# TensorE's order in an attention step: the turns of queries, keys, context and normalised rows grouped differently, and ScalarE's squares reordered

## What was changed

On TensorE, the turn of the twice-normed rows (`xn2`) moves from behind projection 2 to just ahead of the turn of the first half of the probabilities. The turn of the keys (j = 0) moves up to follow the turn of the next tile's x and context, ahead of the logits and of the second half of the values, and lands in bank 4 of `work` instead of in `turn`. The turn of the first queries goes ahead of the output projection, whose first two parts now follow each other, and the turns of the second and third queries follow each other behind them. On ScalarE, the squares of query groups 2 and 3 move ahead of the copies of the twice-normed rows, and those of query group 4 to between the two copies of turned probabilities.

```diff
@@ ScalarE, step
                 if has(t, 0):
                     squares(t, 1)
+                if has(t, 0):
+                    squares(t, 2)
+                    squares(t, 3)
                 if has(t, -2):
...
                     act.activation(x2_h[:, p, :, :], turned, ACT.Copy).then_inc(x2_high, 1)
-                if has(t, 0):
-                    squares(t, 2)
                 if has(t, -1):
                     probs_high(t, 0)
                 if has(t, 0):
-                    squares(t, 3)
+                    squares(t, 4)
                 if has(t, -1):
                     probs_high(t, 1)
-                if has(t, 0):
-                    squares(t, 4)
...
-                    act.activation(kt_h[:, :, :], turn[:, 0, :].rearrange("p (h n) -> p h n", h=NKV),
+                    act.activation(kt_h[:, :, :], work[:, 4, :].rearrange("p (h n) -> p h n", h=NKV),
...
-                                       turn[:, 1 - j % 2, :].rearrange("p (h b n) -> p b h n", h=4, b=2),
+                                       turn[:, j % 2, :].rearrange("p (h b n) -> p b h n", h=4, b=2),
@@ VectorE: q_low and the low part of the keys read the same banks (turn[j % 2], work[4])
@@ TensorE
                 if j == 0:
                     pe.wait_ge(x_split, t + 1)
-                    wait_for(pe, proj_taken, t * 6)
+                    wait_for(pe, qk_split, t * 5)
...
             def turn_heads(j):
                 col = QF if j == 0 else (j - 1) * BANK
-                bank = j % 2
+                bank = work[:, 4, :] if j == 0 else turn[:, (j - 1) % 2, :]
...
             def turn_probs(t, u):
-                pe.wait_ge(qk_split, t * 5 + (u + 4))
                 pe.wait_ge(probs_ready, t * 2 + (u + 1))
...
             def turn_qk(t, j):
-                if j == 1:
-                    if has(t, 1):
-                        pe.wait_ge(x_split, t + 2)
-                if j > 1:
+                if j == 0:
+                    pe.wait_ge(proj_taken, t * 6 + 6)
+                if j == 2 and has(t, 1):
+                    pe.wait_ge(x_split, t + 2)
+                if j > 2:
                     pe.wait_ge(qk_split, t * 5 + (j - 1))
...
                 for j in range(6):
+                    if j == 5 and has(t, -2):
+                        pe.wait_ge(xn2_ready, t - 1)
+                        for kc in range(KC):
+                            ins_ = pe.transpose(yb[:, C + kc * P:C + kc * P + P], xn2[:, p, kc * P:kc * P + P], ident[:, :])
+                        ins_.then_inc(x2_turned, 1)
                     if j == 5 and has(t, -1):
                         turn_probs(t - 1, 0)
                     if has(t, 0):
                         project(t, j)
-                    if j == 2 and has(t, -2):
-                        pe.wait_ge(xn2_ready, t - 1)
-                        for kc in range(KC):
-                            ins_ = pe.transpose(yb[:, C + kc * P:C + kc * P + P], xn2[:, p, kc * P:kc * P + P], ident[:, :])
-                        ins_.then_inc(x2_turned, 1)
...
                         turn_tile(np_, t + 1)
+                    if u == 1 and has(t, 0):
+                        turn_qk(t, 0)
                     if u == 1 and has(t, -2):
...
-                for g in range(NKV):
-                    if has(t, 0):
-                        turn_qk(t, g)
-                    if g == 3 and has(t, 0):
-                        turn_qk(t, 4)
-                        scores(t, 0)
-                    if has(t, -1):
-                        output_heads(t - 1, g)
+                if has(t, 0):
+                    turn_qk(t, 1)
+                if has(t, -1):
+                    output_heads(t - 1, 0)
+                    output_heads(t - 1, 1)
+                if has(t, 0):
+                    turn_qk(t, 2)
+                    turn_qk(t, 3)
+                if has(t, -1):
+                    output_heads(t - 1, 2)
+                if has(t, 0):
+                    turn_qk(t, 4)
+                    scores(t, 0)
+                if has(t, -1):
+                    output_heads(t - 1, 3)
```

More of the change, by code:

```diff
@@ L652, in step @@
                     dve.wait_ge(qk_high, t * 5 + 1)
-                    dve.scalar_tensor_tensor(kt_l[:, :, :], turn[:, 0, :].rearrange("p (h n) -> p h n", h=NKV),
+                    dve.scalar_tensor_tensor(kt_l[:, :, :], work[:, 4, :].rearrange("p (h n) -> p h n", h=NKV),
                                              w_small[:, 7:8], kt_h[:, :, :], ALU.mult, ALU.subtract
@@ L719, in turn_heads @@
                 col = QF if j == 0 else (j - 1) * BANK
-                bank = j % 2
+                bank = work[:, 4, :] if j == 0 else turn[:, (j - 1) % 2, :]
                 for i in range(4):
-                    ins_ = pe.transpose(turn[:, bank, i * P:i * P + P], qk[:, col + i * HD:col + (i + 1) * HD],
-                                        ident[:, :])
+                    ins_ = pe.transpose(bank[:, i * P:i * P + P], qk[:, col + i * HD:col + (i + 1) * HD], ident[:, :])
                 ins_.then_inc(qk_turned, 1)
```

## The computation

```
x = x + tanh(g_xattn) * attention(layernorm(x), ctx)
  q = (layernorm(x) @ Wq + bq)     16 heads of 128, then rmsnorm with qn_w
  k, v = ctx @ Wk + bk, ctx @ Wv + bv    4 heads of 128, k with rmsnorm by kn_w
  probs = softmax(q k^T / sqrt(128) + mask)     each kv head serves 4 query heads
  attention = (probs @ v) @ Wo
x = x + tanh(g_ffn) * ffn(layernorm(x))    8 experts, the 2 best per token, and one shared
```

## The kernel as it stood

| | us |
|---|---|
| median of 3 runs | 1182.36 (1180.46 to 1183.92) |
| profiled execution, its own time | 1183.13 |
| span of its trace | 1181.4 |
| PE busy in the span | 1087.7 (92%) |
| DVE, POOL, ACT busy in the span | 827.3, 685.6, 681.4 |
| PE busy from 40 to 690 us (attention steps), in three stretches | 241.57 of 250, 245.79 of 250, 147.24 of 150 |
| granted PE clock in those stretches | 1.00 |
| PE idle ahead of the output projection (L62), waiting for VectorE's low part, 40 to 690 us | 11.2 in 29 waits |

### One profiled run, no edit

One profiled execution on the slowest core, in us unless ns is written; L12 is line 12 of the kernel. 1 busy time (PEld: TensorE's weight loads), 2 busy tenths in 40 slices (PEclk: granted clock), 3 DMA queues, 4 the chain that ended last, 5 costly groups with the idle time before them and its releaser, 6 DMA issues. The chain is left out here.

```text
span 1181.4 us, 27436 instructions
## 1 busy us (share of the span) xinstructions
PE 1087.7 (92%) x8498; PEld 962.2 (81%) x8499; DVE 827.3 (70%) x1718; ACT 681.4 (58%) x2324; POOL 685.6 (58%) x881
## 2 busy tenths in 40 slices
PE   4799999999999999999999999669999799999982
PEld 3688888888888888888888888558778799998872
DVE  5878878878878887887887887447544366654564
ACT  5667766776775776776677677232333255554220
POOL 4577777776777777777778677220676000001775
PEclk9899999999999999999999999779999899999996
DMA  8011211111121121121111111082676444443385
GB/s 298 23 44 46 73 48 46 60 59 46 50 69 46 41 78 41 46 76 43 46 59 60 46 41 43 27 269 73 208 226 224 155 130 126 140 125 107 113 269 171
DMA packets 104160, 114.77 MB, mean 97 GB/s; under 512 B 10153, under 2 KB 91442, under 8 KB 103730
## 3 DMA queue, kind: packets, MB, share of 16 engines
q1 hardware_dynamic: 89074, 86.84, 23.3%
q0 software_dynamic: 6144, 16.79, 4.2%
q10 hardware_dynamic: 8896, 10.55, 2.9%
HBM read 63.29 MB, written 50.86 MB: 97 GB/s over the span
## 5 line engine op out<-in xcount | busy, mean ns | idle before, releaser
L399 ACT ACTIVATE sq_junk<-qk 128x128 bf16<-128x128 f32 x640 | 188.5, 298 | 57.2 <-DVE qk L541 57.0
L1180 POOL DMA_INDIRECT ex_all<-sorted_y,slot x64 | 67.0, 1047 | 186.8 <-DMA sorted_y<-raw_p 167.6
L343 POOL TENSOR_TENSOR rnorm<-meansq,neg_half 128x4 f32<-128x4 f32 x160 | 161.7, 1011 | 12.5
L62 PE MATMUL yb<-wo_h,ot_h 128*128 128x256 f32 x512 | 155.1, 303 | 12.4 <-DVE ot_l L648 12.4
L528 DVE TENSOR_TENSOR qt_l<-turn,qt_h 128x512 f16<-128x512 f32 x128 | 85.6, 689 | 89.8 <-ACT qt_h L489 89.8
L64 PE MATMUL yb<-wo_h,ot_l 128*128 128x256 f32 x512 | 144.6, 282 | 0.0
L63 PE MATMUL yb<-wo_l,ot_h 128*128 128x256 f32 x512 | 144.1, 282 | 0.0
L348 POOL TENSOR_TENSOR qk<-qk,rnorm 128x512 f32<-128x512 f32 x128 | 133.4, 1042 | 10.1
L325 POOL TENSOR_TENSOR probs<-probs,row_max 128x512 f32<-128x512 f32 x64 | 69.0, 1078 | 98.6 <-DVE row_max L565 98.6
L399 ACT ACTIVATION_READ_ACCUMULATOR sq_junk<-qk 128x1 f32 x640 | 121.1, 189 | 0.0
L541 DVE TENSOR_TENSOR qk<-work,bias 128x512 f32<-128x512 f32 x160 | 105.9, 679 | 17.7 <-PE work L64 17.7
(11 more groups left out here) (214 smaller groups left out, 3494.4 us busy)
## 6 DMA issues: line engine op xcount, KB each, us to landing
sorted_x<-zeros SPq DMA_DIRECT2D x32, 288.0 KB, 2.7
raw_p<-sorted_x SPq DMA_DIRECT2D x36, 256.0 KB, 2.7
sorted_y<-raw_p SPq DMA_DIRECT2D x36, 256.0 KB, 2.2
xt<-in_x_dram SPq DMA_DIRECT2D x32, 128.0 KB, 2.1
ct<-in_ctx_dram SPq DMA_DIRECT2D x32, 128.0 KB, 2.2
xr<-in_x_dram SPq DMA_DIRECT2D x32, 128.0 KB, 2.0
x_scratch<-x SPq DMA_DIRECT2D x32, 128.0 KB, 1.7
x_scratch<-xn SPq DMA_DIRECT2D x32, 128.0 KB, 1.8
```

The costliest lines, as they stand in the source:

```text
L62: eng.matmul(out, stat_hi, mov_hi, start=first, stop=False)
L343: pool.tensor_tensor(rnorm[:, s], meansq[:, s], neg_half[:, s], ALU.pow).then_inc(rn_ready, 1)
L399: ins_ = act.activation(sq_junk[:, col:col + HD], qk[:, col:col + HD], ACT.Square, scale=1.0 / QK_GAIN, accum_out=sumsq[:, 4 * j + h:4 * j ...
L1180: pool.indirect_dma_start(picked[:, t, s, :], None, sorted_y, bass.IndirectOffsetOnAxis(ap=slot[:, s, t:t + 1], axis=0)).then_inc(y_in[n], 16)
```

## Measured

Slower: a run takes 1.2% more time than it did.

The changed kernel takes 1196.88 us (median of 4 runs, 1195.31 to 1197.87) against 1181.98 us for the kernel before on the same chip: a ratio of 1.0124, with a 95% interval of 1.0105 to 1.0143. It is slower by about 15 us. The span of the profiled execution is 1194.8 us.

A forecast was written before the change was run, and what follows sets the result against it. TensorE and the ScalarE-VectorE chain were taken to bound the 22.6 us step together; 0.9 us saved against a 0.8 us later start left 0.1 to 0.2 us a step, 3 to 6 us in all: 1177 us, range 1160 to 1191.

The forecast's parts named there:

- the first copy would come some 1.1 us later: ScalarE, attention step: group 3's squares, about 1.2 us, ahead of the first copy of the probabilities delay it some 1.1 us.
- TensorE would stop ahead of the values for VectorE's low part: Attention step: VectorE's low part waits for the later first copy of the probabilities, so TensorE should stop ahead of the values.
- the output projection would begin about 0.8 us later: TensorE, attention step: the later copy, through VectorE's low part, should start the output projection about 0.8 us later.
- from its start to the last query turn the new order needs some 0.9 us less: TensorE, from output projection start: two turns taken from between and that turn alone ahead of the scores save 0.9 us.
- 0.1 to 0.2 more: Attention step: the ring's net gain of 0.1 to 0.2 us, over about 31 steps 3 to 6 us.
- the old wait ahead of the projection: TensorE's one regular wait, 0.43 us, for VectorE's low part of the attention output; the first queries' turn, 0.35 us, fills it.
- 0.7 to 0.8 us if nothing else binds: TensorE's saving per step: 0.2 us for each of two removed stretches of turns, plus 0.35 us from the filled wait.
- The way to the other side: Last query turn still waits for VectorE's low parts, later start isn't won back: 0.4 us a step, 1195 us in all.
- the chance for slower (0.21): Whole kernel: chance 0.21 of slower by over 0.3%, beside 0.52 for faster by over 0.3% and 0.27 for within 0.3%.

## Afterwards

### Why the prediction was wrong

The main cause of the loss: ScalarE now takes the squares of query group 3 ahead of its first copy of the turned probabilities. That copy starts 1.07 us later in each step, VectorE's low part waits for it, and TensorE waits 0.92 us ahead of its products with the values. The output projection begins 0.77 us later, and the rest of the step returns only 0.27 of it, so each step is 0.50 us longer. With these squares put back and all of TensorE's new order kept, the kernel took 1184.29 us (ratio 1.0010, 0.9999 to 1.0021) instead of 1196.88 (1.0124); with the new order of squares alone in the kernel before, it took 1203.74 us (1.0176). Both directions agree.

Right, in mechanism and size: that the first copy would come some 1.1 us later (1.07), that TensorE would stop ahead of the values for VectorE's low part (0.92 us), and that the output projection would begin about 0.8 us later (0.77). The Trainium skill, in "PSUM — Partial Sum Buffer", section "Engine vs sequencer instructions", says that ScalarE's queue is strictly first in, first out; the trace agrees: the bank with the probabilities was turned by about 325.5 us, and its copy started at 326.70 us, right behind the squares and copies listed ahead of it.

The step that failed: "from its start to the last query turn the new order needs some 0.9 us less" (from the start of the output projection), which was to return the delay of 0.8 us and 0.1 to 0.2 more. From the start of the output projection to the scores the kernel before took 6.10 us and the changed one 5.99: it returned 0.11 us. Another 0.16 us came back behind it, because one group's low part, and not two, now stands between the scores and VectorE's taking of them (1.44 us instead of 1.60). Two errors are in that term.

- It was too large even without any wait. Only one group of turns leaves that stretch. Two parts of the projection in a row (2.94 us), two groups of turns (0.79 without a wait), one part (1.50) and one group (0.44) are 5.67 us, 0.43 less than 6.10, not 0.9. Even with the 0.16 us behind it, that is less than the 0.77, so the step would still have been longer. With the wait named next taken away, by ScalarE's copy of the values put later, the stretch took 5.65 us and the kernel 1187.20 (ratio 1.0037): still over the kernel before.
- It left out what the turn of query group 3 waits for. That group alone is scaled by ScalarE, behind GpSimd's power and behind the copies that stand ahead of it in ScalarE's list. In the old order 1.5 us of products stood between the turns of groups 2 and 3; turned right behind group 2, it comes before its input. The eight turns held TensorE for 1.11 us, and for 0.79 with that copy of the values put later.

The same wait is why TensorE's new order brought nothing even with the squares put back: TensorE came to this turn earlier in the step, GpSimd's power didn't (it ended 12.75 us after the first square, and 12.52 in the changed kernel), and the wait grew to 0.52 us. With the squares put back and this one turn returned to its place behind the third part of the projection, the kernel took 1167.88 us (ratio 0.9881, 0.9865 to 0.9898), 14 us under the kernel before. So the rest of TensorE's new order (the keys' turn with the context's, the normalised rows' with the probabilities', the first queries' into the old wait ahead of the projection) does bring time: a step of 22.15 us (66.79 to 709.13 us over 29 steps) against 22.61, 0.46 us. All of it lies behind the start of the output projection, which comes 10.08 us after the first square in both, as a mean of 29 steps: from there to the scores it is 5.71 us instead of 6.11, and on to VectorE's taking of them 1.54 instead of 1.60. This is the stretch that the first queries' turn has left, to fill the old wait. The groupings ahead of the projection don't bring its start forward; whether they make room for that turn was not tried apart. The prediction's 0.7 to 0.8 us if nothing else binds is reached by no run.

The two causes are not a sum. The squares put back gave about 13 us, and the copy of the values put later about 10, out of the 15 lost. Returning the turn of group 3 to its place gave 3.8 us with the squares as changed (1193.11 us, ratio 1.0084), and 16.4 with the squares put back. With the squares as changed, the wait that this takes away is only 0.3 us a step, and half of it is lost again, because two groups' low parts then stand ahead of VectorE's taking of the scores (1.60 us instead of 1.44). With the squares put back that wait is the larger one.

The way to the other side that the prediction named, that the later start isn't won back, at 0.4 us a step and 1195 us, is what happened, at 0.51 us and 1197 us. That its number came so close is luck, for its reason was another: it was to be the last query turn waiting for VectorE's low parts, and it was the turn of group 3 waiting for ScalarE's scaling. With that way priced from rows and the gain resting on one difference of 0.9 us that no row supported, the chance for slower (0.21) was too low.

### What to carry to other kernels

When several engines run fixed lists in a ring, a saving on one of them counts in full only if nothing that it hands on, or waits for, comes later: follow each moved instruction to its first reader and each pulled-up one to its last input. Work that nobody waits for soon, like the squares here, goes behind the copy that the next engine is waiting for. Grouping like operations takes away the work that stood between them, and that work may have been what covered a wait; so group only those whose inputs are ready by then.

### What the runs showed of the hardware

A wait can hide inside a row of the trace: eight turns that lost 0.32 us between the fourth and the fifth (1.11 us by starts, 0.79 for the same row once ScalarE's copy of the values was put later and the wait gone) showed a wait of 0.16 us in 10 steps between 200 and 600 us and none in the others, since the modelled duration of four turns, 0.60 us, covers more than the 0.35 to 0.44 us that they hold TensorE.

Busy shares were no guide to what bound the step. TensorE was busy for 245.79 of 250 us between 290 and 540 us in the kernel before, and a step could still be shortened by 0.46 us (2%) without a change to any product.
